# Two grouped-query layers with their filling at other slots and another order on GpSimd, and the gated layer rebuilt as one stream of 128 heads

## The diff under test

In the grouped layers the keys' pieces go from slots 9-14 to 5-10, the output's pieces and the ends of the layer norm go to later slots, and GpSimd ends the norm of two steps ago in the middle of a step instead of that of the step before at the end. The gated layer's three functions go; a new one runs 128 heads as the grouped layers do. Queries are made for four batches at once from split operands, kept with the keys in memory and stacked from there; probabilities and values stay plain floats, so that the weighing is one product; two output banks let batches follow each other. The context of the next batch is split during a batch, once the keys and values of that batch are made.

```diff
-        small_attention(nc, a, Small("L2", False, 32 ** -0.5), scratch_norm, scratch_w, X, ident, minus_half)
+        gated_attention(nc, a, scratch_norm, scratch_w, X, ident)
...
-        turn_at = {(0, 1): 4, (0, 4): 5, (0, 17): 6, (0, 20): 7, (3, 17): 8, (3, 20): 9, (4, 17): 10, (5, 17): 11,
+        turn_at = {(0, 0): 4, (0, 14): 5, (0, 17): 6, (0, 20): 7, (3, 17): 8, (3, 20): 9, (4, 17): 10, (5, 17): 11,
                    (7, 17): 12, (7, 20): 13, (8, 17): 14, (9, 17): 15}
-        query_at = {(0, 23): 4, (1, 1): 5, (1, 23): 6, (2, 1): 7, (5, 23): 8, (6, 1): 9, (6, 23): 10, (7, 1): 11,
-                    (9, 23): 12, (10, 1): 13, (10, 23): 14, (11, 1): 15}
+        query_at = {(0, 23): 4, (1, 0): 5, (1, 23): 6, (2, 0): 7, (5, 23): 8, (6, 0): 9, (6, 23): 10, (7, 0): 11,
+                    (9, 23): 12, (10, 0): 13, (10, 23): 14, (11, 0): 15}
         piece_at = {(0, 7 + c): (1, c) for c in range(4)} | {(0, 28 + c): (2, c) for c in range(4)}
-        piece_at |= {(3, 8 + 2 * c): (3, c) for c in range(4)} | {(8, 22 + c): (4, c) for c in range(4)}
-        piece_at |= {(9, 1 + c): (5, c) for c in range(4)}
-        key_slots, value_slots = range(9, 15), range(20, 29)
-        output_slots = (7, 8, 8, 10, 12, 12, 14, 16, 16, 17, 18, 19)
+        piece_at |= {(3, 8 + 2 * c): (3, c) for c in range(4)} | {(8, 27 + c): (4, c) for c in range(4)}
+        piece_at |= {(9, 4 + c): (5, c) for c in range(4)}
+        key_slots, value_slots = range(5, 11), (20, 20, 21, 23, 24, 24, 26, 28, 28)
+        output_slots = (8, 11, 12, 12, 13, 14, 15, 16, 16, 19, 22, 25)
...
-            return (Sb[0], Sb[1], R, E)[u] if u < 4 else A
+            return (Sb[0], Sb[1], R, E)[u] if u < 4 else A if u % 2 == 0 else R
...
             for k in range(4):
                 add_bo(k)
             split_values(0, 0)
+            split_context(1, 0)
             for n in range(STEPS0):
-                more = n + 1 < STEPS0
                 if n >= 1:
                     repeat(n - 1, 1)
                 if n == 0:
                     add_bo(4)
-                    add_bo(5)
-                for c in range(DC):
-                    if c == 2:
-                        split_values(n, 1)
-                    if more:
+                if n + 1 < STEPS0:
+                    for c in range(1, DC):
                         split_context(n + 1, c)
-                repeat(n, 0)
-                for s in (17, 20):
+                split_values(n, 1)
+                if n >= 2:
+                    power(n - 2)
+                    new_row(n - 2)
+                for s in (14, 17, 20):
+                    if s == 17:
+                        repeat(n, 0)
                     if (n, s) in turn_at:
                         add_bo(turn_at[n, s])
-                if n >= 1:
-                    power(n - 1)
-                if more:
+                if n + 2 < STEPS0:
+                    split_context(n + 2, 0)
+                if n + 1 < STEPS0:
                     split_values(n + 1, 0)
-                if n >= 1:
-                    new_row(n - 1)
             repeat(STEPS0 - 1, 1)
-            power(STEPS0 - 1)
-            new_row(STEPS0 - 1)
+            for n in (STEPS0 - 2, STEPS0 - 1):
+                power(n)
+                new_row(n)
...
             def output(n, half):
                 act.wait_ge(scaled, 2 * n + half + 1)
-                if n >= 1 and half == 0:
-                    act.wait_ge(out_ready, n)
+                if n >= 1:
+                    act.wait_ge(out_ready if half else half_read, n)
                 act.activation(o_h[:, half, :], o[:], ACT.Copy).then_inc(o_hi, 1)
 
             for c in range(DC):
@@ -664,7 +665,7 @@
                         spread_out(n - 1, 1)
                     if s == 5 and n >= 1:
                         output(n - 1, 1)
-                    if s == 15 and more:
+                    if s == 11 and more:
                         key(n + 1)
                     if s == 19:
                         spread_out(n, 0)
@@ -766,7 +767,7 @@
                 g = u % 4
...
                 if part == 0:
                     if u >= 4:
-                        take("A", q_lo, u + 1)
+                        take("R" if u % 2 else "A", q_lo, u + 1)
                     pe.wait_ge(st_lo, 4 * (3 * (u // 8) + 1))
                     pe.wait_ge(h_lo, 4 * (u // 4 + 1))
                 l, r = ((wq_l, h_h), (wq_h, h_l), (wq_h, h_h))[part // 2]
@@ -794,8 +795,8 @@
                 for g in range(part % 2 * 2, part % 2 * 2 + 2):
                     last = pe.matmul(R[0:L, :], l[:, half, g * L:(g + 1) * L], r[:, half, g, :],
                                      start=unit == 0 and g == 0, stop=unit == 11 and g == 3)
-                if unit == 11:
-                    last.then_inc(out_ready, 1)
+                if unit == 5 or unit == 11:
+                    last.then_inc(half_read if unit == 5 else out_ready, 1)
 
             def fill(n, s):
 
@@ -804,15 +805,17 @@
                     spread_inv(n - 1, 1)
                 if s == 18:
                     spread_inv(n, 0)
-                for first in (1, 23):
+                for first in (0, 23):
                     if (n, first) in query_at and first <= s < first + 6:
                         queries(query_at[n, first], s - first)
                 if (n, s) in turn_at:
                     turn_rows(turn_at[n, s])
                 if more and s in key_slots:
                     keys(n + 1, s - key_slots[0])
-                if more and s in value_slots:
-                    values(n + 1, s - value_slots[0])
+                if more:
+                    for part in range(9):
+                        if value_slots[part] == s:
+                            values(n + 1, part)
                 if n >= 1:
                     for unit in range(12):
                         if output_slots[unit] == s:
@@ -961,9 +964,9 @@
                     split_kv(1, 0)
                 if n == B - 1 and s == 0:
                     split_kv(1, 1)
+                if s == 12 and more:
+                    key(n + 1)
                 if s == 16:
-                    if more:
-                        key(n + 1)
                     invert(n, 0)
                 if s == 20:
                     scale(n, 0)
@@ -978,15 +981,15 @@
                         scale(n - 1, 1)
                     elif s == 6:
                         low_output(n - 1, 1)
-                    elif s == 21:
+                    elif s == 27:
                         take_output(n - 1)
-                    elif s == 23:
+                    elif s == 28:
                         statistics(n - 1)
-                    elif s == 25:
+                    elif s == 29:
                         moments(n - 1)
                         variance(n - 1)
-                    elif s == 27:
-                        norm(n - 1)
+                if n >= 2 and s == 3:
+                    norm(n - 2)
 
             vec.memset(q_s[:].bitcast(F32), 0.0).then_inc(cleared, 1)
             vec.memset(k_s[:].bitcast(F32), 0.0).then_inc(cleared, 1)
@@ -1014,6 +1017,7 @@
                     fill(n, s)
             turned(HEADS0 - 1)
             n = STEPS0 - 1
+            norm(n - 1)
             scale(n, 1)
             low_output(n, 1)
             take_output(n)
...
+def gated_attention(nc, a, scratch_norm, scratch_w, X, ident):
...
+    q_dram = nc.dram_tensor("mha_queries", [B, 3, 4, P, L], F32, kind="Internal").ap()
+    k_dram = nc.dram_tensor("mha_keys", [B, 3, 4, P, KEYS], F32, kind="Internal").ap()
...
+        v_s = sb("v_s", [KT, 2, 3, D])
...
+        pt = sb("pt", [KT, 4, 3, L])
...
+        def fillings(n):
+            of = []
+            if n == 0:
+                of += [("row", 4 + k, [k // 2]) for k in range(4)]
+            if n in (1, 2):
+                of.append(("query", 2 * n + 2, [0] * 6))
+            if n >= 1:
+                of.append(("inverse", n - 1, [1]))
+            if n in (1, 2):
+                of.append(("query", 2 * n + 3, [1] * 6))
+            if n + 1 < B:
+                of += [("key", 4 * n + 4, [2, 2, 2, 2, 3, 3]), ("key", 4 * n + 5, [3, 3, 4, 4, 4, 4])]
+            if n >= 1:
+                of.append(("output", n - 1, [5, 5, 5, 6, 6, 6]))
+            if n + 1 < B:
+                of += [("value", 3 * n + 3 + t, [7 + 2 * t] * 3 + [8 + 2 * t] * 3) for t in range(3)]
+                of += [("key", 4 * n + 6, [13, 13, 13, 13, 14, 14]), ("key", 4 * n + 7, [14, 14, 15, 15, 15, 15])]
+            return of
+
+        before = [("key", t) for t in range(4)] + [("value", t) for t in range(3)]
+        order = before + [(kind, k) for n in range(B) for kind, k, _ in fillings(n)]
+        order += [("inverse", B - 1), ("output", B - 1)]
...
+            def store_queries(u):
+                sp.wait_ge(q_lo, u + 1)
+                for part, src in enumerate((q_h, q_h, q_l)):
```

(362 more changed lines are left out.)

805 lines of the change are left out of this document (186 added, 619 removed).

## The computation

```python
a = _layer_norm(audio_kv, ln_gamma, ln_beta)
Q = (hidden_states @ Wq.T).reshape(B, Tt, HEADS, HEAD_DIM).transpose(0, 2, 1, 3)
K = (a @ Wk.T).reshape(B, Ta, HEADS, HEAD_DIM).transpose(0, 2, 1, 3)
V = (a @ Wv.T).reshape(B, Ta, HEADS, HEAD_DIM).transpose(0, 2, 1, 3)
scores = jnp.einsum('bhtd,bhsd->bhts', Q, K) * scale
scores = jnp.where(mask, scores, jnp.float32(-jnp.inf))
attn = jax.nn.softmax(scores, axis=-1)
out = jnp.einsum('bhts,bhsd->bhtd', attn, V)
out = out.transpose(0, 2, 1, 3).reshape(B, Tt, D)
out = out @ Wo.T
return hidden_states + jnp.tanh(gate) * out
```

## The kernel as it stood

| | |
|---|---|
| median of three executions (lowest, highest) | 3444.75 us (3440.35, 3448.9) |
| profiled execution: its time, its span | 3439.98 us, 3437.8 us |
| granted clock, mean | 0.948 |
| busy: PE, PEld, DVE, ACT, POOL | 89%, 81%, 54%, 49%, 28% |
| first and last maximum of the grouped layers | 152.7, 904.8 us |
| first and last maximum of the gated layer | 987.9, 1343.2 us |
| first load of the wide layer's context | 1369.1 us |
| TensorE busy, 300 to 400 us and 1100 to 1200 us | 92.79, 89.96 us |
| TensorE idle until GpSimd's spread copy, grouped layers | 30.1 us, 14 times |
| TensorE idle until the gated layer's stacked keys | 21.0 us, 8 times |

### Its profile

How to read it: one execution, slowest core, us unless ns; L and a number is a source line. 1 busy time by engine, 2 the same in 40 slices (tenths; PEclk the granted TensorE clock), 3 DMA queues, 4 the chain that set the end, 5 groups by cost and what they waited for, 6 DMA issues and landing times. The chain is left out here.

```text
span 3437.8 us, 51997 instructions
## 1 busy us (share of the span) xinstructions
PE 3062.2 (89%) x18252; PEld 2783.8 (81%) x18252; DVE 1861.1 (54%) x4413; ACT 1671.6 (49%) x4130; POOL 964.2 (28%) x737
## 2 busy tenths in 40 slices
PE   4579998999678887889999999989999999999699
PEld 4478887888567775779899998988898999999597
DVE  5368787887545555544454545554545444454531
ACT  2367777777524443344444444433444444444250
POOL 0123333232111110223344343431343344344200
PEclk7689999999889998999999999999999999999799
DMA  7633232221232332754444434337434444343111
GB/s 270 175 93 93 76 92 75 76 79 53 61 87 66 81 89 69 210 142 104 104 104 103 116 89 116 96 98 193 121 93 114 95 104 112 91 104 75 37 46 55
DMA packets 283495, 348.69 MB, mean 101 GB/s; under 512 B 170700, under 2 KB 200568, under 8 KB 283264
## 3 DMA queue, kind: packets, MB, share of 16 engines
q1 hardware_dynamic: 283264, 345.68, 38.3%
HBM read 253.55 MB, written 68.08 MB: 94 GB/s over the span
## 5 line engine op out<-in xcount | busy, mean ns | idle before, releaser
L2569 DVE TENSOR_TENSOR wide_pc_l<-wide_C,wide_pc_h 128x448 fp32r<-128x448 f32 x256 | 159.6, 624 | 367.7 <-ACT wide_pc_h L2215 367.4
L861 DVE CUSTOM_DVE_ANT_0 gqa_probs<-gqa_S,gqa_mask 112x375 f32<-112x375 f32 x512 | 276.8, 541 | 140.5 <-PE gqa_S L702 137.0
L2355 PE MATMUL wide_A<-wide_ctx_h,wide_wk_l 128*128 128x376 f32 x1024 | 348.0, 340 | 4.6 <-DVE wide_wk_l L2530 4.6
L2355 PE MATMUL wide_A<-wide_ctx_l,wide_wk_h 128*128 128x376 f32 x1024 | 344.8, 337 | 0.0
L2355 PE MATMUL wide_A<-wide_ctx_h,wide_wk_h 128*128 128x376 f32 x1024 | 344.1, 336 | 0.0
L2543 DVE SCALAR_TENSOR_TENSOR wide_k_l<-wide_A,wide_vecs,wide_k_h 128x375 fp32r<-128x375 f32 x256 | 155.5, 607 | 333.1 <-ACT wide_k_h L2184 332.9
L579 ACT ACTIVATE gqa_probs<-gqa_probs,gqa_neg_max 112x375 f32<-112x375 f32 x512 | 309.4, 604 | 17.0 <-DVE gqa_neg_max L861 16.9
L710 PEld LDWEIGHTS gqa_T<-ident,gqa_probs 112*125 112x125 f32 x1536 | 236.0, 195 | 98.5 <-ACT gqa_probs L579 63.1
L710 PE MATMUL gqa_T<-ident,gqa_probs 112*125 112x112 f32 x1536 | 268.3, 285 | 52.3 <-ACT gqa_probs L579 34.4
L2341 PE MATMUL wide_C<-wide_pt_h,wide_nat_l 125*128 125x448 f32 x768 | 286.8, 373 | 29.7 <-DVE wide_pc_l L2569 27.0
L568 ACT ACTIVATE gqa_pt_h<-gqa_T 125x336 fp32r<-125x336 f32 x512 | 230.0, 449 | 151.6 <-PE gqa_T L710 149.2
(11 more groups left out here) (331 smaller groups left out, 8398.5 us busy)
## 6 DMA issues: line engine op xcount, KB each, us to landing
wide_ctx_raw<-ctx_transposed SPq DMA_DIRECT2D x64, 752.0 KB, 5.0
wide_nat_raw<-in_ctx SPq DMA_DIRECT2D x64, 750.0 KB
wide_q<-wide_queries SPq DMA_DIRECT2D x64, 448.0 KB, 13.9
wide_queries<-wide_pt_h SPq DMA_DIRECT2D x64, 224.0 KB, 2.9
wide_queries<-wide_pt_l SPq DMA_DIRECT2D x64, 224.0 KB, 3.6
wide_o<-wide_appended SPq DMA_DIRECT2D x64, 224.0 KB, 6.8
gqa_ctx_raw<-ctx_transposed SPq DMA_DIRECT2D x16, 752.0 KB, 4.4
L_k_s<-L_k_h SPq DMA_DIRECT2D x64, 188.0 KB, 4.3
```

Source lines behind the costliest of these rows:

```text
L861: vec.tensor_tensor_reduce(probs[:, H % PROBS, :], Sb[H % 2][0:L, 0:S], mask[:, n % 2, :], -1.0, FLT_MAX, ALU.add, ALU.min, neg_max[:, h:h ...
L2355: last = pe.matmul(A[t % 2][:, 0:KEYS], l[:, c, cols], r[:, c, :], start=c == 0 and k == 0, stop=c == DC - 1 and k == 2)
L2569: vec.tensor_tensor(w_pc_l[:, c, :, cols], C[c % 2][:, 0:4 * L].rearrange("p (j l) -> p j l", j=4), w_pc_h[:, c, :, cols], ALU.subtract).t ...
```

## Measured

About level: a run takes 0.19% more time than it did.

The changed kernel takes 3452.16 us (median; 3444.31 to 3459.09) against 3444.84 us; the ratio is 1.0019, 95% interval [1.0012, 1.0026]. It is slower by 0.2%, where 97 us less were forecast.

A forecast was written before the change was run, and what follows sets the result against it. TensorE was taken to set the gated layer's pace. Gated batches 53 us, preparation and tail 28 and grouped layers 16 sum to 97 us off 3444.75, giving 3347 us, range 3300 to 3388.

The forecast's parts named there:

- The forecast's gain in the grouped layers: Grouped layers: two row operations no longer ahead of the copy TensorE awaits; about 30 us over 16 steps, counted as 16.
- The seven batches of the gated layer: Gated heads: 11 to 12 us less TensorE time per batch, 4 us given back; net 7.5 us, seven times, 53 us.
- The first mis-sized term: Weighing in a gated batch: 144 matmuls, about 8 us, become 48 plain-float ones, an estimated 5 us.
- the old queries: Queries in a gated batch: 64 matmuls, about 8 us, become wide ones for four batches, near 2 us per batch.
- The waits for stacks: Start of a gated batch: the 2.6 us wait for key stacks goes, since scores run three heads ahead.
- the 28 us given back in return: Gated batches: 4 us lost each, as keys wait for GpSimd's context split and stacks go through memory.
- The preparation: Before the gated heads, about 73 us: no separate turning of all eight batches, loads overlap queries; 25 us less.
- the end of the layer: Tail of the gated layer, after its heads: 3 us less.
- the last batch: Eighth batch of the gated heads: 21 us, without filling; no gain counted for it.
- The strongest way to the other side: Gated heads wait for their chain, stacks arrive late: batch 52 us, preparation unchanged, about 3470 us; chance of slower 0.03.

## Looking back

### Why the prediction was wrong

The forecast was 3347 us; the changed kernel took 3452.16 us, 7 us more than before. Three steps failed: a new wait in the grouped layers stood at nothing, and two terms of the gated layer's batch were mis-sized.

**The main cause: one small operation on GpSimd.** The change moved the layer norm's power (the variance to the power of minus one half, one column) from behind the spread copy (the reciprocals of the row sums, spread for TensorE) to behind the context split and the last values, and the norm that needs it to the beginning of the next step. VectorE, which gives every head its maximum, stood there for 61.4 us in 14 waits, up to 5.0 us each, and TensorE behind it. With the power alone moved to the start of the step, the kernel took 3388.23 us instead of 3452.16, and the grouped layers 725.3 us instead of 786.0 (752.1 before the change). So this order costs 64 us, turning a gain of 27 us in the grouped layers into a loss of 34; by the times of the kernels, against the grouped layers of before beside the new gated layer (3418.98 us), a gain of 31 us into a loss of 33. The step that failed is this wait, which the sum put at nothing: the operations taken from GpSimd's end were priced by what they had held up, not by who now waits for them. The Trainium skill says in "PSUM — Partial Sum Buffer", section "Engine vs sequencer instructions", that the queues of ScalarE, VectorE and GpSimd are strictly first in, first out. The trace agrees: the power had its input at 754.6 us and began at 764.85 us, when the operation issued ahead of it was done.

The forecast's gain in the grouped layers, 16 us, came from two operations no longer standing ahead of the spread copy that TensorE waits for. That mechanism agrees with the traces: TensorE's wait for the copy was 30.1 us before and 2.7 us with the power first. That the gain is 27 us does not measure this term alone, since other pieces moved too, and one step of sixteen, where a wait for a weight went, holds 7.4 us of it.

**The seven batches of the gated layer, forecast 7.5 us shorter each, 53 us in all, gave 9 us**: 324.0 us instead of 333.4, from maximum to maximum. The first grew from 46.7 to 52.0 us; the others, about 47.7 us before, took 44.2 to 46.6.

The first mis-sized term is the weighing: forecast from 8 to 5 us per batch, it went from about 7.6 us (0.48 us per head) to 11.0 us (16 heads at 0.69 us). With two thirds of the products left out the kernel took 3411.14 us, 41 us less, so the term lies on TensorE's path. The second is the old queries, forecast from 8 to 2 us per batch. Here I misread the rows: the 64 entries and 8 us are what the stretch from 1050 to 1150 us holds, and that is two batches. One batch has 32, the 16 at 1089.53 us and these, and then those of the next batch (kernel before):

```profile
1091.90 1.06 PE L1549 MATMUL L_A<-L_h_t,L_wq 128*128 x8
...
1092.97 1.04 PE L1549 MATMUL L_A<-L_h_t,L_wq 128*128 x8
...
1137.16 1.95 PE L1549 MATMUL L_A<-L_h_t,L_wq 128*128 x16
```

The 32 of a batch took 3.4 us from start to start. The new ones took 2.55 us each (1110.70 to 1113.25), and two are made in each of two of the seven batches, none in the others. So about 13 us could be had here in all, not 42. The loop makes 16 products per batch, so each plain-float product shows as two entries and took 0.21 us. Priced so, the 48 products of the weighing are an estimated 10 us, near the 11.0 measured; the forecast's 5 us had taken an entry for a product.

By these rows the weighing is short of the forecast by about 45 us (3.4 us more instead of 3 us less, seven batches) and the queries by 29, together more than the 44 us that the batches are short. Part of the difference are waits that the forecast had not counted: in the gated layer TensorE stood 13.9 us for exponentials and 8.0 us for maxima before, and under 1 us now. The waits for stacks (21.0 us before) went as forecast, and the 28 us given back in return are close to TensorE's 24.8 us of waits for the context split, 15.15 of them in the first batch. The rest I did not split.

**The preparation, forecast 25 us shorter, is shorter by 19** from the last grouped matmul to the first maximum (73.1, now 54.5 us); the end of the layer, forecast 3 us shorter, by 4. But the last batch, forecast unchanged, took 28.0 us from its first maximum to its last instead of 21.9; it has almost no filling, and the dearer weighing stands there too. The 15.15 us that the first batch waits are for a load that stands in the queue behind all of the first batch's stores and stacks. With that load moved ahead the gated heads took 16 us less and began 8 us later, and the kernel took 3441.36 us. So about half of that wait was a matter of order.

**What stood.** The gated layer by itself is worth 28 us, where the forecast had 81: with it and the grouped layers of before the kernel took 3418.98 us against 3446.86 us.

**The strongest way to the other side** was put at every gated head waiting for its chain of maximum, exponential and copy, with 3470 us. It did not come about, as the waits above show; that the time came near this figure is chance, since the loss came from the grouped part, which the forecast had not considered as a way to lose.

### What to carry to other kernels

When an operation moves in an engine's program, list who waits for its result and what now stands ahead of it in its queue, and do so for the smallest operations too: 0.55 us in the wrong place cost 64 us here, since the engine that waited serves every head. When a product changes its type, take its price from the start-to-start distance of the same type, and hold the count of entries against the products that the code makes in that stretch: here 64 entries were two batches of 16 products, not one of 64. And an even result can be a gain and a loss: the milestones of the stages showed +34 and -24 us where the whole moved by 0.2%.

### What the runs showed that I had not expected

A plain-float product with 32 weight columns and 112 moving columns took 0.31 us alone and 0.69 us as three, so about 0.19 us for each further one, and appeared as two records each; with 128 weight columns (the old queries) it took 0.21 us and two records as well. The split form, nine products of high and low parts at about 0.05 us each, was cheaper on TensorE (0.48 us per head), though it is three times as many instructions. And a wait of 5.46 us had a second price: behind it the granted clock was 0.50 for 4.7 us, and a score took 0.63 us instead of 0.41.
